# Three tiles of the last stage fetched by SyncE instead of two, thirteen rows a step

### What is the reference?

```python
Q_h = (x @ Wq + bq).reshape(N, H, D)
K_h = (x @ Wk + bk).reshape(N, H, D)
V_h = (x @ Wv + bv).reshape(N, H, D)
E = (edge_attr @ We + be).reshape(-1, H, D)
src = K_h[src_idx]
dest = Q_h[dst_idx]
score = src * dest / jnp.sqrt(jnp.asarray(D, x.dtype)) * E
score = jnp.exp(jnp.clip(score.sum(-1, keepdims=True), -5.0, 5.0))
msg = V_h[src_idx] * score
wV = jax.ops.segment_sum(msg, dst_idx, num_segments=N)
Z = jax.ops.segment_sum(score, dst_idx, num_segments=N)
h_out = wV / (Z + 1e-06)
...
x = _layernorm(x + h_out)
```

### What does the change do?

SyncE fetches the last three tiles by dst and by src (2 x 296 rows in place of 2 x 168), thirteen rows a step (46 steps in place of 42). It does so ahead of its wait for the scan and ahead of the mask, no longer behind them, and the register load is told to leave out its check that each number lies in range. GpSimd leaves out one more gather by dst and one more by src in the last group.

```diff
--- before.py
+++ after.py
@@ -37,7 +37,9 @@
 ETILES = EGROUPS * EJ
 TQ = 96
 TFULL, TTAIL = E // P, E % P
-TAIL, TSTEP = 2 * (P + TTAIL), 8
+TTILES = 3
+TROWS = (TTILES - 1) * P + TTAIL
+TAIL, TSTEP = 2 * TROWS, 13
 NJ = 8
 NROWS = P * NJ
 NGROUPS = -(-N // NROWS)
@@ -124,8 +126,8 @@
         dst_at = sb("dst_at", [P, EGROUPS, EJ], I32)
 
         rows = sb("rows", [P, EGROUPS * EJ, D])
-        tail = sb("tail", [1, 2, P + TTAIL], I32)
-        tail_rows = sb("tail_rows", [P, 2, D])
+        tail = sb("tail", [1, 2, TROWS], I32)
+        tail_rows = sb("tail_rows", [P, TTILES, D])
 
         x_in = sb("x_in", [P, XSLOTS, NJ * D])
 
@@ -273,8 +275,8 @@
             tile_load(dst_r, dst, 0, index_loaded)
             tile_load(next_r, dst, 1, index_loaded)
             sp.dma_start(bounds[:], bounds_c).then_inc(index_loaded, 16)
-            sp.dma_start(tail[0:1, 0, :], dst[TFULL * P - P:E].rearrange("(a p) -> a p", a=1)).then_inc(tail_loaded, 16)
-            sp.dma_start(tail[0:1, 1, :], src[TFULL * P - P:E].rearrange("(a p) -> a p", a=1)).then_inc(tail_loaded, 16)
+            sp.dma_start(tail[0:1, 0, :], dst[E - TROWS:E].rearrange("(a p) -> a p", a=1)).then_inc(tail_loaded, 16)
+            sp.dma_start(tail[0:1, 1, :], src[E - TROWS:E].rearrange("(a p) -> a p", a=1)).then_inc(tail_loaded, 16)
             sp.dma_start(spare[:], spare_c).then_inc(spare_loaded, 16)
 
 
@@ -343,9 +345,9 @@
 
 
             def tail_row(k, node):
-                end, n = divmod(k, P + TTAIL)
+                end, n = divmod(k, TROWS)
                 t, p = divmod(n, P)
-                to = tail_rows[p:p + 1, t, :] if end else rows[p:p + 1, TFULL - 1 + t, :]
+                to = tail_rows[p:p + 1, t, :] if end else rows[p:p + 1, ETILES - TTILES + t, :]
                 sp.dma_start(to, x1_d[bass.DynSlice(node, 1), :]).then_inc(tail_gathered, 16)
 
             sp.wait_ge(tail_loaded, 32)
@@ -360,30 +362,31 @@
                 last = g == EFULL
                 if g >= 2:
                     sp.wait_ge(ops_turned, (g - 1) * 3)
-                for j in range(EJ - 2 if last else EJ):
+                for j in range(EJ - TTILES if last else EJ):
                     sp.wait_ge(xd_gathered[s][j], per_slot(g, s))
                 if last:
                     sp.wait_ge(tail_gathered, 16 * TAIL)
                 sp.dma_start(x1d[:, s, :, :], rows[:, g * EJ:(g + 1) * EJ, :]).then_inc(x1d_loaded[s], 16)
-                for j in range(EJ - 2 if last else EJ):
+                for j in range(EJ - TTILES if last else EJ):
                     sp.wait_ge(x1s_gathered[s][j], per_slot(g, s))
                 if last:
-                    sp.dma_start(x1s[:, g % XSLOTS, 0:EJ - 2, :], ahead[:, g % AHEAD, 0:EJ - 2, :]).then_inc(x1s_loaded[g % XSLOTS], 16)
-                    sp.dma_start(x1s[:, g % XSLOTS, EJ - 2:EJ, :], tail_rows[:, :, :]).then_inc(x1s_loaded[g % XSLOTS], 16)
+                    sp.dma_start(x1s[:, g % XSLOTS, 0:EJ - TTILES, :], ahead[:, g % AHEAD, 0:EJ - TTILES, :]).then_inc(x1s_loaded[g % XSLOTS], 16)
+                    sp.dma_start(x1s[:, g % XSLOTS, EJ - TTILES:EJ, :], tail_rows[:, :, :]).then_inc(x1s_loaded[g % XSLOTS], 16)
                     sp.dma_start(ea[:, s, 0:ETAIL_J, :], ea96[EFULL * EROWS:TFULL * P, :].rearrange("(j p) f -> p j f", p=P)).then_inc(ea_loaded[s], 16)
                     sp.dma_start(ea[0:ETAIL_P, s, ETAIL_J, :], ea96[TFULL * P:E, :]).then_inc(ea_loaded[s], 16)
                 else:
                     sp.dma_start(x1s[:, g % XSLOTS, :, :], ahead[:, g % AHEAD, :, :]).then_inc(x1s_loaded[g % XSLOTS], 16)
                     sp.dma_start(ea[:, s, :, :], ea96[g * EROWS:(g + 1) * EROWS, :].rearrange("(j p) f -> p j f", p=P)).then_inc(ea_loaded[s], 16)
+                k = g * TSTEP
+                if k < TAIL:
+                    _, nodes = nc.values_load_multi_w_load_instructions(tail_list[0:1, k:min(k + TSTEP, TAIL)], engines=[mybir.EngineType.SP], min_val=0, max_val=N - 1,
+                                                                     skip_runtime_bounds_check_because="src and dst hold rows of x")
+                    for n, node in enumerate(nodes):
+                        tail_row(k + n, node)
                 sp.wait_ge(cont_stored, 48)
                 if g >= 2:
                     sp.wait_ge(cscanned, g - 1)
                 sp.dma_start(mask[:, s, :], cont_d[:, g * EROWS:(g + 1) * EROWS].broadcast_to([DH, EROWS])).then_inc(cmask_loaded[s], 16)
-                k = g * TSTEP
-                if k < TAIL:
-                    _, nodes = nc.values_load_multi_w_load_instructions(tail_list[0:1, k:k + TSTEP], engines=[mybir.EngineType.SP], min_val=0, max_val=N - 1)
-                    for n, node in enumerate(nodes):
-                        tail_row(k + n, node)
 
             for j in range(EJ):
                 for t in range(2):
@@ -431,7 +434,7 @@
                 for s in range(2):
                     pool.wait_ge(x1_stored[s], needs[s])
                 needs = []
-                for j in range(EJ - 2 if g == EFULL else EJ):
+                for j in range(EJ - TTILES if g == EFULL else EJ):
                     pool.indirect_dma_start(rows[:, g * EJ + j, :], None, x1_d, rows_at(dst_at, g, j)).then_inc(xd_gathered[g % 2][j], 16)
                     if j < 2 and g + 1 < EGROUPS:
                         needs.append(need_of(g + 1, j))
```

### What did one profiled run look like?

How to read it: one execution, slowest core, us unless ns; L and a number is a source line. 1 busy time by engine, 2 the same in 40 slices (tenths; PEclk the granted TensorE clock), 3 DMA queues, 4 the chain that set the end, 5 groups by cost and what they waited for, 6 DMA issues and landing times. The chain is left out here.

```text
span 1244.2 us, 26292 instructions
## 1 busy us (share of the span) xinstructions
PE 1020.4 (82%) x5213; PEld 644.2 (52%) x5213; DVE 954.9 (77%) x4294; ACT 690.2 (55%) x1522; POOL 931.5 (75%) x980
## 2 busy tenths in 40 slices
PE   5999999989999999999999505787868877787882
PEld 2455555548877777787777402333334333333430
DVE  4444444436999999999999962787887788888895
ACT  2555454432678787887878662344444444444552
POOL 6777777777777777777777767777777677777777
PEclk9999999989999999999999856888898899989996
DMA  7888878544566666776767544444444434344430
GB/s 169 240 229 226 224 228 226 132 143 123 160 211 223 217 217 217 218 227 208 236 204 229 155 154 111 119 118 128 126 125 118 112 109 134 110 122 116 133 113 30
DMA packets 173276, 206.41 MB, mean 166 GB/s; under 512 B 103879, under 2 KB 118280, under 8 KB 173205
## 3 DMA queue, kind: packets, MB, share of 16 engines
q1 hardware_dynamic: 139233, 159.18, 41.0%
q0 software_dynamic: 31232, 45.98, 15.8%
q10 hardware_dynamic: 2740, 0.60, 0.3%
HBM read 101.24 MB, written 77.56 MB: 144 GB/s over the span
## 5 line engine op out<-in xcount | busy, mean ns | idle before, releaser
L457 POOL DMA_INDIRECT out<-rows,put_at x196 | 190.6, 972 | 59.7 <-issue 36.9
L435 POOL DMA_INDIRECT rows<-agg_d,dst_at x194 | 184.3, 950 | 65.9 <-issue 53.9
L419 POOL DMA_INDIRECT agg_d<-rows,put_at x196 | 188.1, 960 | 59.8 <-issue 54.3
L410 POOL DMA_INDIRECT rows<-in_x,src_i x196 | 185.3, 945 | 62.5 <-issue 59.4
L450 POOL DMA_INDIRECT node_work<-agg_d,src_i x194 | 183.1, 944 | 62.9 <-issue 56.7
L700 ACT ACTIVATE node_work<-node_work,nshift,nscale 128x96 f32<-128x96 f32 x392 | 145.6, 454 | 87.9 <-DVE nshift L956 87.8
L468 PE MATMUL ps<-ident,x_in 128*96 128x128 f32 x588 | 85.0, 282 | 101.1 <-DMA ea<-in_edge_attr 96.9
L833 DVE SCALAR_TENSOR_TENSOR ps<-hidden,ps 96x512 f32<-96x512 f32 x49 | 33.9, 693 | 124.7 <-ACT hidden L679 124.7
L745 ACT ACTIVATE nT<-ps 96x512 f32<-96x512 f32 x99 | 56.6, 590 | 128.0 <-PE ps L468 127.5
L468 PEld LDWEIGHTS ps<-ident,x_in 128*96 128x96 f32 x588 | 66.2, 132 | 106.6 <-issue 106.3
L735 ACT ACTIVATE rows<-yc,cshift,cscale 128x96 f32 (+1 forms) x196 | 75.5, 456 | 78.9 <-DVE cshift L1076 77.2
(11 more groups left out here) (149 smaller groups left out, 2207.8 us busy)
## 6 DMA issues: line engine op xcount, KB each, us to landing
agg_d<-zeros SPq DMA_DIRECT2D x40, 480.0 KB
x_in<-in_x SPq DMA_DIRECT2D x49, 384.0 KB
node_work<-agg_d SPq DMA_DIRECT2D x49, 384.0 KB, 4.2
agg_d<-node_work SPq DMA_DIRECT2D x49, 384.0 KB, 4.6
out<-node_work SPq DMA_DIRECT2D x49, 384.0 KB
mask<-cont_d SPq DMA_DIRECT2D x49, 208.0 KB
ein<-rows SPq DMA_DIRECT2D x49, 192.0 KB
mask<-cont_d SPq DMA_DIRECT2D x49, 192.0 KB, 3.3
```

The lines of the kernel that those rows point to most:

```text
L410: pool.indirect_dma_start(rows[:, g * EJ + j, :], None, x, rows_at(src_i, g, j)).then_inc(xs_gathered[g % 2][j], 16)
L419: pool.indirect_dma_start(agg_d, rows_at(put_at, g, j), rows[:, g * EJ + j, :], None).then_inc(agg_added[g % 2][j], 16)
L435: pool.indirect_dma_start(rows[:, g * EJ + j, :], None, x1_d, rows_at(dst_at, g, j)).then_inc(xd_gathered[g % 2][j], 16)
L457: pool.indirect_dma_start(out, rows_at(put_at, g, j), rows[:, g * EJ + j, :], None, bounds_check=N - 1, oob_is_err=False).then_inc(out_sca ...
```

### How long did it take before?

| what | us |
|---|---|
| median of three runs | 1244.13 |
| the profiled execution's own time | 1245.98 |
| its span | 1244.2 |
| GpSimd: last gather of x1 by src begins | 991.21 |
| GpSimd: first and last scatter into out begin | 992.45, 1241.44 |
| ScalarE: the last group's rows begin (four operations, 1.54 us) | 1232.93 |
| SyncE: eight masks in steps with single rows | 940.68 to 1008.84 |
| SyncE: five masks in steps without | 1167.19 to 1200.38 |

### What was expected?

The prediction took GpSimd alone to set the end: 1244.1 us less 2.5 for two dropped gathers and 3.7 for the shorter wait on SyncE's copy gave 1237.9, forecast as 1238.0 us, range 1236.0 to 1243.0.

### Did it help?

The kernel now needs 4.7% more time.

The kernel takes 1304.69 us (median of 8 runs, 1302.94 to 1306.43) against 1245.1 us for the kernel before on the same chip: a ratio of 1.0473, 95% interval 1.0458 to 1.0487, or about 60 us more. The span of the profiled execution is 1306.0 us against 1244.2. Ratios compare fast runs alone and so leave out one slow run, of 1719.10 us at a granted clock of 0.57 in place of 0.92, of the kernel before with its list shifted.

What follows compares the result with a forecast made beforehand.

Steps and rivals of the forecast that it cites:

- The step that failed: In SyncE's step after the change, loading the list of node numbers was put at about 1.0 us.
- the sum for SyncE's step: SyncE after the change: transfers 2.0 us, list about 1.0, checks nothing, thirteen rows 5.4, mask 0.5; 8.9 us in all.
- the 9.74 us read from eight masks: SyncE's average step with tail rows before the change, taken as 9.74 us and set against 8.9 us after.
- 33 us sooner: End of the compute, near 1201 us, about 33 us sooner and far ahead of GpSimd's last scatters; no further gain.
- GpSimd does set the end: GpSimd's indirect transfers follow one another without pause and set the end; each instruction dropped is worth 1.25 us.
- the wait of 4.02 us before the last gathers: GpSimd's idle time for SyncE's copy ahead of the last src gathers, usually 0.30 us; its going saves 3.7 us.
- the two dropped gathers: GpSimd issues one gather by dst and one by src fewer, saving 2.5 us.
- The other side: Thirteen rows and longer list load take SyncE above about 9.7 us, compute gates scatters; 1270 us at 10.3; slower 0.09.
- 0.8 us of margin per step: SyncE's step was put at 8.9 us; above about 9.7 us the compute's last group would gate the scatters.

### Why was the prediction wrong?

The forecast was 1238.0 us, and faster by over 0.3% at 0.81; the kernel took 1304.69 us.

**The main cause: where each load of node numbers begins.** The change reads its list in steps of thirteen four-byte numbers, 52 bytes apart, so three of four steps begin off a multiple of 16 bytes. Those loads took about 3.3 us (2.96 to 3.57); the fourth took 1.30 to 1.55 us. A long load delays all that SyncE issues behind it: TensorE's waits for the edge attributes that SyncE loads grew from 96.9 to 138.5 us, and GpSimd waited for SyncE's copies at its last gathers and for the compute at its last scatters. With nothing changed but the layout of the list, each step's numbers beginning at a multiple of 64 bytes, the median load fell from 3.19 to 1.53 us, SyncE's step from 10.83 to 9.55 us, and the kernel from 1304.69 to 1248.59 us. That is 56 of the 60 us; of the 66.7 us by which the forecast was missed, the other 10.6 are taken up under the smaller miss. The other way round, the kernel before with its list shifted by a single number, the loads of eight taking 1.95 in place of 0.78 us, took 1275.36 us in place of 1244.94.

**The step that failed: about 1.0 us for each load of the list.** In the sum for SyncE's step that is the 0.78 us of a load of eight with a little added for five more numbers. The mean of the 46 loads was 2.77 us, 1.8 us more, and that is nearly all of the 1.9 us by which SyncE's step, at 10.83 us, was longer than the 8.9 us of the sum. About 1.3 of the 1.8 us came from where the loads began, and 0.5 us from the thirteen numbers even at an aligned start (1.53 us). The profile before could not show it, as all its loads began at multiples of 32 bytes. The Trainium skill (DMA: Bandwidth & Descriptors, Latency and other measured facts) gives such a load a floor of about 600 ns; by this floor the list is no reason to worry, and the traces agree with it as a floor only: 0.695 us was the shortest load of eight, and the long loads of the change took five times as much as the page's figure.

**A smaller miss in the same sum.** The prediction put SyncE's step at 8.9 us. Even the steps with a short load are 9.25 to 9.95 us; in one of 9.88 us the load took 1.5 us and not 1.0, the thirteen rows 5.8 us and not 5.4, and all else about 0.1 us more. With the layout mended the step was 9.55 us, the load's 0.5 us and about 0.1 us above the sum. That equals the kernel before over the same 45 steps (754.00 to 1183.78 us), whose steps with single rows took 9.64 us on average (754.00 to 1149.08 us, 41 steps) and not the 9.74 us read from eight masks. So the compute would not have ended 33 us sooner in any case. Its last rows began at 1233.48 us against 1232.93 before, GpSimd waited 8.7 us for it, and the mended kernel is 0.25% slower than the one before. The forecast needed both the start and the length of the loads to come out as assumed.

**What held.** GpSimd does set the end where SyncE keeps up. With two tiles and eight rows a step kept, and only the rows put ahead of the wait and the check left out, SyncE's step followed the compute at 8.1 us on average (757.87 to 1090.66 us over 41 steps), the compute ended 59 us sooner, the wait of 4.02 us before the last gathers was gone, and the kernel took 1241.67 us, a ratio of 0.9981. Moving the rows and leaving out the check are sound together; what each brings alone was not tried. In the change the new place brought nothing, since the change with the rows back behind the mask took 1303.42 us, in a single run. In the mended kernel, the change with its list laid out anew, the scatters did begin sooner, at 985.01 us against 992.45. Of these 7.4 us the two dropped gathers are 2.5 and the shorter wait for SyncE's copy (1.24 in place of 4.02 us) is 2.8; the compute then gave the lead away.

**The other side.** The prediction named the right danger, SyncE's step going over about 9.7 us, priced it at 1270 us for 10.3 us a step, and gave a slower kernel 0.09. It saw the danger in thirteen rows and a longer list load, and not in where the loads begin. The step was 10.83 us. It should have had far more weight: 0.8 us of margin per step rested on two terms, the load and the rows, of which neither had a row at the size that the change would use.

**How the 60 us show.** GpSimd's waits for SyncE's copies grew from 4.3 to 34.2 us and those for the compute's last groups from 0.3 to 38.9 us. One slow queue reached the end by two ways, first the slots of the ring, then the groups that there were to scatter.

### What carries over to other kernels?

When the number of items per step changes, look at where each step's piece now begins and not only at how long it is: a count that is no multiple of four, here 13 in place of 8, moved three loads of four off a multiple of 16 bytes and made each more than twice as long. Pad the pieces to a common start. And when a queue is to be the pace of a stage for some 46 steps, take the margin per step from rows at the new size, or put the risk of a miss into the chances: 1 us a step is 46 us here (1.28 us a step was 56 us of the kernel's time).

### What did the runs show of the hardware?

- SyncE's load of numbers from SBUF into registers took 0.78 us for eight and 1.2 to 1.7 us for thirteen where it began at a multiple of 16 bytes; elsewhere 1.95 us for eight, 1.7 to 2.0 us for seven and 2.9 to 3.6 us for thirteen. Starts are counted from the beginning of the list. Divided by the count, that is about 0.10 to 0.12 us a number against 0.23 to 0.28 us. Starts 4, 8 and 12 bytes past the multiple were alike: 3283, 3292 and 3242 ns at steps 1, 2 and 3 of the change (52, 104 and 156 bytes). A start at 208 bytes, a multiple of 16 and not of 32, was short (1424 ns). Why an uneven start makes the load slow was not tried.
- The Trainium skill (Runtime: NRT & Kernel Launch, Instruction fetch mechanics) puts register loads from HBM at about 200 ns a register. The loads timed here are from SBUF, so none of them tests that figure; the unaligned ones came out near it, at about 0.25 us a number, and the aligned ones at about half of it.
- Without the check of its range, a list load is followed by the first row 0.15 us later (load from 971.1 to 972.6 us, row at 972.74); with it, in the kernel before, 2.2 us lay between the end of the load of eight numbers and the first row (load from 961.2 to 962.0 us, row at 964.21), most of it the checks.
